# Expert-block kernel (retention layer plus mixture of experts): bf16 copies of down moved, turn of h one product later

## The chip, the cores and the metric

One Trainium2 chip, all 8 of its cores; each core works on one of the 8 sequences, with no exchange between them. The metric is device time in microseconds of the slowest core.

## What is computed

x is 8 x 2048 x 1024 in float32, one 2048 x 1024 sequence for each core. Cut to what matters:

```
xn = layernorm(x)
# retention: 16 heads of 64, decay mask, no softmax
scores = (xn Wq)(xn Wk)^T * decay / 8 ;  o = scores (xn Wv)
s = groupnorm(o over channels-of-head x positions) @ Wout
# mixture of experts on the same xn: 16 experts, 4 of them for each token
w, idx = top 4 of sigmoid(xn @ router^T) in the best 2 of 4 groups, scaled
y_e = (silu(xn @ w_gate[e]^T) * (xn @ w_up[e]^T)) @ w_down[e]^T     # 1024 -> 512 -> 1024
out = x + s * silu(sum over the token's experts of w_e * y_e)
```

## The kernel before

The program is written engine by engine, with semaphores by hand. `arena` is one SBUF tensor and `parena` one PSUM tensor, so the profile shows those two names for nearly everything; lines tell the operations apart.

**First stage, 32 steps.** Four groups of 512 positions by eight head pairs. Each step projects q and k (L496 is q, L505 is k), turns k (L515), makes scores, outputs and state increments (L526, L538, L544, L557), and with them, on some steps, a half of v (L442) and the turn of a normed 128-row tile of x (L435). In steps 4 to 11 TensorE also makes the router's logits, `route(k)` for k = 0 to 7 at L461, one after every step's k projection, in order on TensorE. `route(k)` reads the k-th 128-row slice of x transposed (1 MB, float32), which SyncE fetches (`load_xt`, issue at L262) into two buffers; slice k is asked for when `route(k-2)` is done. SyncE issues the loads of x (L257) and the stores of normed x (L269) in between. The semaphore `t_R` counts the routes. VectorE then works out the routing through step 31.

**Second stage.** s = o Wout for 16 tiles of 128 positions (L680), with bias and evictions, while the table of tokens is made.

**Third stage, 79 expert blocks.** Tokens are sorted by expert in blocks of 128 slots. Blocks are worked on by `i` = 0 to 78; `s = i % 5` is the weight slot in SBUF and `r = i // 5`, and the block's number is `b = 16*s + r`: each of the five slots walks through 16 neighbouring blocks. GpSimd issues, for each block, an indirect DMA of gate and up together (`gate_up`, L345, 4 MB of float32 read, 2 MB of bf16 written), one of down (`down`, L353, 1 MB of bf16 out of the DRAM tensor `wdb`) and one gather of 128 rows of normed x (`rows`, L337, 256 KB). Where a block has the expert that its slot holds already, its indices lie out of bounds and the DMA moves nothing. A host calculation of the routing from the reference's inputs gives the blocks i at which a slot's weights change, besides 0 to 4. On core 0 they are 6, 12, 14, 20, ...; core 1: 13, 21, 22, 24, 25, 33, ...; core 2: 6, 13, 17, ...; core 3: 7, 9, 20, ...; core 4: 8, 11, 17, ...; core 5: 7, 16, 18, ...; core 6: 9, 18, ...; core 7: 11, 13, 20, ...; 14 or 15 of them on every core.

GpSimd's queue of issues, block i of its loop: wait for `up(i)`, issue `gate_up(i+5)`; wait for `down(i-1)`, issue `down(i+4)`; wait for the turn of rows i+2, issue `rows(i+10)`. All DMAs that GpSimd issues, direct and indirect, go through one DMA queue (q0 of the profile).

`wdb` is the bf16 form of the down weights. It is made by 16 DMAs from DRAM to DRAM (L328; each reads 2 MB of float32 and writes 1 MB of bf16), one for each expert: four are tied to `t_R` at 2, 4, 6 and 7, then, at `t_R` = 8, the load of Wout (L327) and the other twelve. `down(0)` waits for all 16 (semaphore `d_cv`).

TensorE, block i: `gate(i)` (L636), `up(i)` (L645), `down(i-1)` (L669), `h_turn(i)` (L657, four transposes of the 128 x 512 product h), `row_turn(i+2)` (L626, eight transposes of the gathered rows). VectorE: `h_mult(i)` (L1173, silu(gate) times up), `y_evict(i-1)` (L1185), `ht_evict(i)` (L1179). ScalarE: silu of gate (L1370), its half of y (L1378), for i-1 = 8, 74, 75 and 77 some issues of loads of x (L1361), then `row_evict(i+2)` (L1356). SyncE stores each block's y (256 KB, L301).

**Tail.** GpSimd gathers y with 64 indirect DMAs (L413), four for each of 16 tiles; TensorE sums them with diagonal weights (L739), ScalarE and VectorE finish, SyncE stores.

The functions that the diff touches:

Of the kernel before, what the change touches and what calls it, by code (L numbers as in the profile page):

```python
# [36 lines left out]
NE = 16  # L37
NK = 8
NI = 32
NB = 79  # L40
NS = 5
# [25 lines left out]
def build_program():  # L67
# [18 lines left out]
    with contextlib.ExitStack() as es:  # L86
# [19 lines left out]
        def bank(b, w=512, o=0):  # L106
            return PS[:, b * 512 + o:b * 512 + o + w]
# [13 lines left out]
        wdn = [ab(o + 4096, 2048) for o in slot]  # L121
# [186 lines left out]
        @block.gpsimd  # L308
        def _(gpsimd):
            gpsimd.wait_ge(d_x[0], 16)  # L310
            gpsimd.dma_start(out=wqk[0], in_=wqk_d[0:128, :]).then_inc(d_wqk[0], 16)
            for i in range(2):
                gpsimd.dma_start(out=wv[:, i * 4096:(i + 1) * 4096],
                                 in_=wv_d[:, i * 4096:(i + 1) * 4096]).then_inc(d_wv[i], 16)
            for hp in range(1, NP):
                if hp >= 3:
                    gpsimd.wait_ge(t_q, hp - 2)
                gpsimd.dma_start(out=wqk[hp], in_=wqk_d[hp * 128:(hp + 1) * 128, :]).then_inc(d_wqk[hp], 16)
            for i in range(4):
                gpsimd.memset(xb[i].bitcast(F32), 0.0).then_inc(p_ini, 1)  # L320

            for e in range(NE):
                if e < 4:
                    gpsimd.wait_ge(t_R, (2, 4, 6, 7)[e])
                if e == 4:
                    gpsimd.wait_ge(t_R, NK)
                    gpsimd.dma_start(out=wout, in_=wout_d).then_inc(d_wo, 16)  # L327
                gpsimd.dma_start(out=wdb_d[e * 128:(e + 1) * 128, :],  # L328
                                 in_=wd_d[e * 128:(e + 1) * 128, :]).then_inc(d_cv, 16)

            lim_x = gpsimd.to_reg(L - 1)
            lim_w = gpsimd.to_reg(NE * 128 - 1)

            def rows(i):
                r, s = i // NS, i % NS
                b = PER * s + r
                gpsimd.indirect_dma_start(  # L337
                    out=xb[i % 8], out_offset=None, in_=xn_d,
                    in_offset=bass.IndirectOffsetOnAxis(ap=TOK[:, b:b + 1], axis=0),
                    bounds_check=lim_x, oob_is_err=False).then_inc(d_xb[i % 8], 16)  # L340

            def gate_up(i):
                r, s = i // NS, i % NS
                b = PER * s + r
                gpsimd.indirect_dma_start(  # L345
                    out=wgu[s], out_offset=None, in_=wgu_d,
                    in_offset=bass.IndirectOffsetOnAxis(ap=IDX[:, b:b + 1], axis=0),
                    bounds_check=lim_w, oob_is_err=False).then_inc(d_gu[s], 16)

            def down(i):  # L350
                r, s = i // NS, i % NS
                b = PER * s + r
                gpsimd.indirect_dma_start(  # L353
                    out=wdn[s], out_offset=None, in_=wdb_d,
                    in_offset=bass.IndirectOffsetOnAxis(ap=IDX[:, b:b + 1], axis=0),
                    bounds_check=lim_w, oob_is_err=False).then_inc(d_wd[s], 16)

            gpsimd.wait_ge(v_idx, 1)

            gpsimd.wait_ge(t_V, 2 * NT)  # L360
            for q in range(8):
                gpsimd.wait_ge(d_xs[q], 32)
            gate_up(0)

            gpsimd.wait_ge(t_k, 24)
            gpsimd.wait_ge(t_inc, 24)
            gpsimd.wait_ge(t_o, 24)
            gate_up(1)
            gpsimd.wait_ge(d_cv, 16 * NE)
            down(0)  # L370
            down(1)

            gpsimd.wait_ge(t_k, NI)
            gpsimd.wait_ge(t_inc, NI)
            gpsimd.wait_ge(t_o, NI)
            gate_up(2)
            down(2)
            for i in range(4, 8):
                if i == 7:
                    gpsimd.wait_ge(t_br, 2)  # L380
                gpsimd.memset(xb[i].bitcast(F32), 0.0).then_inc(p_ini, 1)
            gate_up(3)
            down(3)
            gpsimd.wait_ge(v_tok, 1)
            gpsimd.wait_ge(p_ini, 8)
            for i in range(8):
                rows(i)

            gpsimd.wait_ge(v_wj, 1)
            gpsimd.wait_ge(t_tab, 4)  # L390
            gate_up(4)
            down(4)
            for i in range(2):
                gpsimd.wait_ge(t_xt, i + 1)
                rows(i + 8)
            for i in range(NB):
                if i + NS < NB:
                    gpsimd.wait_ge(t_u, i + 1)
                    gate_up(i + NS)
                if i >= 1 and i + NS - 1 < NB:  # L400
                    gpsimd.wait_ge(t_y, i)
                    down(i + NS - 1)
                if i + 10 < NB:
                    gpsimd.wait_ge(t_xt, i + 3)
                    rows(i + 10)
            for q in range(4):
                gpsimd.wait_ge(d_ys[q], 16 * ((NB - q + 3) // 4))
            gpsimd.wait_ge(t_y, NB)
            for t in range(NT):
                if t >= NG:  # L410
                    gpsimd.wait_ge(t_z, t - NG + 1)
                for j in range(4):
                    gpsimd.indirect_dma_start(  # L413
                        out=yg[t % NG][j], out_offset=None, in_=y_d,
                        in_offset=bass.IndirectOffsetOnAxis(ap=SLI[:, t * 4 + j:t * 4 + j + 1], axis=0)
                    ).then_inc(d_yg[t % NG], 16)

        @block.tensor
        def _(tensor):
# [299 lines left out]

            tensor.wait_ge(v_s, 2 * NT - 2)  # L720
            for i in range(NB + 1):
                if i < NB:
                    gate(i)
                    up(i)
                if i >= 1:
                    down(i - 1)
                if i < NB:
                    h_turn(i)
                if i + 2 < NB:
                    row_turn(i + 2)  # L730

            def z_sum(t):
                tensor.wait_ge(d_yg[t % NG], 64 * (t // NG + 1))
# [18 lines left out]
        def _(vector):  # L752
# [449 lines left out]
                    vector.memset(STT[0][:, 0:1], 0.0).then_inc(v_wj, 1)  # L1202

            for i in range(NB + 1):
                if i < NB:
                    h_mult(i)
                if i >= 1:
                    y_evict(i - 1)
                if i < NB:
                    ht_evict(i)  # L1210

            def diagonals(t):
                if t >= 2:
# [24 lines left out]
        def _(scalar):  # L1238
# [126 lines left out]
            for i in range(NB + 1):  # L1365
                if i < NB:
                    scalar.wait_ge(t_g, i + 1)
                    if i >= 2:
                        scalar.wait_ge(v_h, i - 1)
                    scalar.activation(sgf[i % 2], bank(0), AF.Silu).then_inc(a_sg, 1)  # L1370
                if i >= 1:
                    u = i - 1
                    scalar.wait_ge(t_y, u + 1)
# [12 lines left out]
                    if u == 77:  # L1386
                        scalar.wait_ge(t_xt, NB)
                        load_x(3)
                if i + 2 < NB:
                    row_evict(i + 2)  # L1390

            for t in range(NT):
                scalar.wait_ge(t_z, t + 1)
# [80 lines left out]
```

## Time and profile before

| what | us |
|---|---|
| median of 3 runs (lowest, highest) | 991.74 (989.4, 998.68) |
| the profiled execution, device time | 983.96 |
| its span, first to last instruction, slowest core (core 1) | 982.4 |
| spans of the other cores | 947.4 to 980.1 |
| TensorE busy on core 1 | 834.2 (85%) |
| block loop on core 1: start of the first `gate`, end of the last `down` | 378.4, 877.7 |

The profiled execution took 1.6 us more than the span of its slowest core, and 7.8 us less than the median run. Rows of the trace give times from the start of that core's span.

### The profile page before, as it was taken

The numbers are of one execution on the slowest core, as the hardware profiler recorded it, in microseconds if no ns is written. First come the engines' busy times: TensorE is split into PE (matmuls) and PEld (weight loads), VectorE is DVE, ScalarE is ACT, GpSimd is POOL, SyncE is SP. The second block draws the span as 40 slices with busy tenths as digits, with TensorE's granted clock in tenths as the row PEclk, the third lists the DMA queues.
The fourth block names the chain that finished last, engine by engine and source line by source line (L and its number), as shares of the span: only waits on it lengthen the run. The fifth ranks groups of instructions, "written<-read, shape, count | busy, mean of one in ns | idle before, by whom it ended". The sixth has DMA issues, their size and how long they took to land.

```text
span 982.4 us, 16773 instructions; the slowest of 8 cores (947.4 to 982.4 us)
## 1 busy us (share of the span) xinstructions
PE 834.2 (85%) x5320; PEld 409.7 (42%) x5320; DVE 396.2 (40%) x878; ACT 339.5 (35%) x585; POOL 324.5 (33%) x340
## 2 busy tenths in 40 slices
PE   3969795888997999999995899989999999953554
PEld 2434342444443444555542455545555555421111
DVE  3246562555676874323221222323222323223455
ACT  3335453454565002334331233323333334311111
POOL 1000002000001106455542345435554554107884
PEclk9979997999998999999997899989999999987677
DMA  8997997999999948567799583985938755988986
GB/s 185 228 256 200 183 216 139 124 108 108 110 121 166 235 110 171 155 120 227 142 247 203 197 184 119 166 233 126 250 105 174 148 163 121 228 327 238 284 274 231
DMA packets 59234, 179.83 MB, mean 183 GB/s; under 512 B 24076, under 2 KB 24460, under 8 KB 52368
## 3 DMA queue, kind: packets, MB, share of 16 engines
q0 software_dynamic: 36544, 118.58, 63.4%
q1 hardware_dynamic: 19872, 50.69, 14.9%
q10 hardware_dynamic: 2736, 9.50, 2.6%
q8 instruction: 47, 0.77, 0.3%
q14 instruction: 35, 0.29, 0.1%
HBM read 528.90 MB, written 50.07 MB: 589 GB/s over the span
## 4 chain that ended last, share of the span: by engine, by line
PE 62%; DMA 18%; POOL 7%; issue 5%; DVE 5%; ACTq 1%; ACT 0%; DVEq 0%; SPq 0%; POOLq 0%
PE parena L636 13%; PE parena L645 12%; PE parena L669 12%; DMA arena<-wgu,arena 7%; POOL arena L413 7%; PE parena L680 5%; DMA arena<-xT 5%; PE parena L496 4%; PE parena L442 4%; PE parena L505 3%; PE parena L626 3%; DMA arena<-mq 3%; DMA arena<-wv 2%; PE parena L657 2%; ACTq L1361 1%
## 5 line engine op out<-in xcount | busy, mean ns | idle before, releaser
L345 POOL DMA_INDIRECT arena<-wgu,arena x79 | 78.2, 990 | 305.1 <-PE parena L645 167.8
L636 PE MATMUL parena<-arena 128*128 128x512 bf16 x632 | 155.4, 390 | 21.1 <-DMA arena<-wgu,arena 21.1
L1173 DVE TENSOR_TENSOR arena<-arena,parena 128x512 bf16<-128x512 f32 x79 | 54.4, 688 | 288.0 <-PE parena L645 272.1
L645 PE MATMUL parena<-arena 128*128 128x512 bf16 x632 | 151.4, 383 | 0.0
L669 PE MATMUL parena<-arena 128*128 128x512 bf16 x632 | 149.3, 379 | 1.3 <-DVE arena L1179 1.3
L1378 ACT CAST arena<-parena 128x512 bf16<-128x512 f32 x79 | 46.3, 586 | 220.3 <-PE parena L669 220.3
L1356 ACT COPY arena<-parena 128x1024 bf16<-128x1024 bf16 x79 | 80.0, 1012 | 78.5 <-PE parena L626 59.3
L353 POOL DMA_INDIRECT arena<-wdb,arena x79 | 78.0, 988 | 70.7 <-PE parena L626 47.1
L337 POOL DMA_INDIRECT arena<-xn,arena x79 | 79.3, 1003 | 62.6 <-DVE arena L1023 39.2
L645 PEld LDWEIGHTS parena<-arena 128*128 128x128 bf16 x632 | 62.5, 99 | 77.1 <-issue 4.3
L636 PEld LDWEIGHTS parena<-arena 128*128 128x128 bf16 x632 | 59.7, 100 | 81.3 <-issue 28.1
L669 PEld LDWEIGHTS parena<-arena 128*128 128x128 bf16 x632 | 61.8, 98 | 75.8 <-issue 1.9
L739 PE MATMUL parena<-arena 128*128 128x512 bf16 x128 | 47.0, 533 | 50.6 <-DMA arena<-y,arena 43.8
L413 POOL DMA_INDIRECT arena<-y,arena x64 | 70.6, 1103 | 52.9 <-DMA y<-arena 35.9
L1185 DVE CAST arena<-parena 128x512 bf16<-128x512 f32 x79 | 54.6, 691 | 75.1 <-PE parena L669 75.1
L1370 ACT ACTIVATE arena<-parena 128x512 f32<-128x512 f32 x79 | 47.2, 597 | 84.4 <-PE parena L636 84.4
L442 PE MATMUL parena<-arena 128*128 128x512 bf16 x256 | 62.4, 393 | 8.5 <-DVE arena L823 8.5
L496 PE MATMUL parena<-arena 128*128 128x512 bf16 x256 | 64.4, 396 | 5.4 <-issue 3.3
L505 PE MATMUL parena<-arena 128*128 128x512 bf16 x256 | 62.6, 389 | 2.7 <-issue 2.7
L680 PE MATMUL parena<-arena 128*128 128x512 bf16 x256 | 57.7, 379 | 1.7 <-DVE arena L1130 1.2
L739 PEld LDWEIGHTS parena<-arena 128*128 128x128 bf16 x128 | 14.6, 122 | 83.0 <-issue 78.8
L626 PE MATMUL parena<-arena 128*128 128x128 bf16 x632 | 48.2, 219 | 0.0
(138 smaller groups left out, 858.6 us busy)
## 6 DMA issues: line engine op xcount, KB each, us to landing
y<-arena SPq DMA_DIRECT2D x79, 256.0 KB, 5.1
wdb<-wd POOLq DMA_DIRECT2D x16, 1024.0 KB, 60.3
arena<-x ACTq DMA_DIRECT2D x18, 512.0 KB, 13.8
arena<-xT SPq DMA_DIRECT2D x8, 1024.0 KB, 21.0
out<-arena SPq DMA_DIRECT2D x16, 512.0 KB, 4.4
arena<-x SPq DMA_DIRECT2D x14, 512.0 KB, 13.2
arena<-wqk POOLq DMA_DIRECT2D x8, 512.0 KB, 12.6
xn<-arena SPq DMA_DIRECT2D x16, 256.0 KB, 20.6
```

The lines of the kernel that those rows point to most:

```text
L337: gpsimd.indirect_dma_start(out=xb[i % 8], out_offset=None, in_=xn_d, in_offset=bass.IndirectOffsetOnAxis(ap=TOK[:, b:b + 1], axis=0), bou ...
L345: gpsimd.indirect_dma_start(out=wgu[s], out_offset=None, in_=wgu_d, in_offset=bass.IndirectOffsetOnAxis(ap=IDX[:, b:b + 1], axis=0), bound ...
L353: gpsimd.indirect_dma_start(out=wdn[s], out_offset=None, in_=wdb_d, in_offset=bass.IndirectOffsetOnAxis(ap=IDX[:, b:b + 1], axis=0), bound ...
L413: gpsimd.indirect_dma_start(out=yg[t % NG][j], out_offset=None, in_=y_d, in_offset=bass.IndirectOffsetOnAxis(ap=SLI[:, t * 4 + j:t * 4 + j ...
L442: mm = tensor.matmul(bank(b), xnT[g % 2][:, k * 512 + c * 128:k * 512 + (c + 1) * 128], wv[:, h * 4096 + k * 512:h * 4096 + (k + 1) * 512] ...
L496: mm = tensor.matmul(bank(0), wqk[hp][:, k * 256:k * 256 + 128], xnT[g % 2][:, k * 512:(k + 1) * 512], start=(k == 0), stop=(k == NK - 1))
L505: mm = tensor.matmul(bank(1), wqk[hp][:, k * 256 + 128:(k + 1) * 256], xnT[g % 2][:, k * 512:(k + 1) * 512], start=(k == 0), stop=(k == NK ...
L636: mm = tensor.matmul(bank(0), xt[i % 2][:, k * 128:(k + 1) * 128], wgu[s][:, k * 512:(k + 1) * 512], start=(k == 0), stop=(k == NK - 1))
L645: mm = tensor.matmul(bank(1), xt[i % 2][:, k * 128:(k + 1) * 128], wgu[s][:, 4096 + k * 512:4096 + (k + 1) * 512], start=(k == 0), stop=(k ...
L669: mm = tensor.matmul(bank(4 + h), ht[i % 2][:, q * 128:(q + 1) * 128], wdn[s][:, q * 1024 + h * 512:q * 1024 + (h + 1) * 512], start=(q == ...
L680: mm = tensor.matmul(bank((0, 6)[t % 2] + h), oo[t][:, k * 128:(k + 1) * 128], wout[:, k * 1024 + h * 512:k * 1024 + (h + 1) * 512], start ...
L1356: scalar.copy(xt[i % 2], bankb(2)).then_inc(a_x, 1)
```

## The change

Four edits. The copies of down: none before `t_R` = 8; then Wout, then ten copies; the other six are issued one behind each of the blocks 0 to 5 of GpSimd's loop, after that block's three fetches. `down` reads the float32 weights `wd` (2 MB instead of 1 MB, cast by the DMA) for the first 15 blocks (r < 3) and `wdb` from then on; the wait for all 16 copies moves from ahead of `down(0)` to ahead of `down(15)`, which GpSimd issues in block 11. The order on TensorE becomes gate(i), h_turn(i-1), up(i), row_turn(i+2), down(i-1). VectorE takes ht_evict(i-1) first, and ScalarE takes row_evict(i+2) ahead of its half of y and ahead of the loads of x.

```diff
-            for e in range(NE):
-                if e < 4:
-                    gpsimd.wait_ge(t_R, (2, 4, 6, 7)[e])
-                if e == 4:
-                    gpsimd.wait_ge(t_R, NK)
-                    gpsimd.dma_start(out=wout, in_=wout_d).then_inc(d_wo, 16)
+            gpsimd.wait_ge(t_R, NK)
+            gpsimd.dma_start(out=wout, in_=wout_d).then_inc(d_wo, 16)
+
+            def convert(e):
                 gpsimd.dma_start(out=wdb_d[e * 128:(e + 1) * 128, :],
                                  in_=wd_d[e * 128:(e + 1) * 128, :]).then_inc(d_cv, 16)
+            for e in range(NE - 6):
+                convert(e)
...
-                    out=wdn[s], out_offset=None, in_=wdb_d,
+                    out=wdn[s], out_offset=None, in_=wd_d if r < 3 else wdb_d,
...
             gate_up(1)
-            gpsimd.wait_ge(d_cv, 16 * NE)
             down(0)
...
                 if i >= 1 and i + NS - 1 < NB:
                     gpsimd.wait_ge(t_y, i)
+                    if i + NS - 1 == 3 * NS:
+                        gpsimd.wait_ge(d_cv, 16 * NE)
                     down(i + NS - 1)
                 if i + 10 < NB:
                     gpsimd.wait_ge(t_xt, i + 3)
                     rows(i + 10)
+                if i < 6:
+                    convert(NE - 6 + i)
...
             for i in range(NB + 1):                       # TensorE
                 if i < NB:
                     gate(i)
+                if i >= 1:
+                    h_turn(i - 1)
+                if i < NB:
                     up(i)
-                if i >= 1:
-                    down(i - 1)
-                if i < NB:
-                    h_turn(i)
                 if i + 2 < NB:
                     row_turn(i + 2)
+                if i >= 1:
+                    down(i - 1)
...
             for i in range(NB + 1):                       # VectorE
+                if i >= 1:
+                    ht_evict(i - 1)
                 if i < NB:
                     h_mult(i)
                 if i >= 1:
                     y_evict(i - 1)
-                if i < NB:
-                    ht_evict(i)
...
                     scalar.activation(sgf[i % 2], bank(0), AF.Silu).then_inc(a_sg, 1)
+                if i + 2 < NB:                            # ScalarE
+                    row_evict(i + 2)
                 if i >= 1:
...
-                if i + 2 < NB:
-                    row_evict(i + 2)
```

## Rows read from the trace of the kernel before

**Rows 1.** The page: busy tenths of core 1 in 40 slices of 24.6 us.
```profile
PE   3969795888997999999995899989999999953554
...
DMA  8997997999999948567799583985938755988986
```

**Rows 2.** Chain of waits of core 1, `up` in two neighbouring blocks: start us, us, what.
```profile
391.58 1.73 PE parena L645 x8
...
397.43 1.73 PE parena L645 x8
```

**Rows 3.** Waits of core 1: who waited for whom, us in total, times, longest us.
```profile
PE parena L636 <- DMA arena<-wgu,arena: 21.1, 4, 11.4
...
PE parena L461 <- DMA arena<-xT: 14.4, 3, 10.0
...
POOL arena L353 <- DMA wdb<-wd: 10.4, 1, 10.4
...
PE parena L657 <- DVE arena L1173: 5.9, 3, 3.5
```

**Rows 4.** Fetches of xT (L262), core 1, issued at 92.6, 100.5 and 133.1 us.
```profile
DMA to landing us min/median/max: 7.3/7.3/7.3
...
DMA to landing us min/median/max: 20.5/20.5/20.5
...
DMA to landing us min/median/max: 24.9/24.9/24.9
```

**Rows 5.** TensorE's timeline, core 1, behind the wait for the last slice of xT.
```profile
158.13 1.94 PE L461 MATMUL parena<-arena 128*32 128x512 f32 x8 [9.98 <-DMA arena<-xT]
...
161.32 2.98 PE L442 MATMUL parena<-arena 128*128 128x512 bf16 x8
```

**Rows 6.** Copies of down (L328), core 1: fifth (issued 161.2), last two (166.4, 166.9).
```profile
DMA to landing us min/median/max: 29.2/29.2/29.2
...
DMA to landing us min/median/max: 120.6/125.0/129.3
```

**Rows 7.** Core 1: down (L353) issued at 298.3, gate and up (L345) at 316.4.
```profile
DMA to landing us min/median/max: 28.2/28.2/28.2
...
DMA to landing us min/median/max: 22.5/22.5/22.5
```

**Rows 8.** Core 1: gather of rows (L337) issued at 496.5; then TensorE's timeline there.
```profile
DMA to landing us min/median/max: 37.0/37.0/37.0
...
532.37 3.46 PE L636 MATMUL parena<-arena 128*128 128x512 bf16 x8 [11.41 <-DMA arena<-wgu,arena]
```

**Rows 9.** Windows, core 1: stretch and its us; busy us; granted clock, DMA share, GB/s.
```profile
166.00:284.00 118.00, 104.32 (x875) 53.30 (x873) 67.29 (x215) 61.70 (x140) 1.42 (x3) 0.97 1.01 115
...
376.00:401.00 25.00, 23.88 (x147) 12.18 (x146) 6.62 (x12) 7.63 (x11) 12.89 (x13) 1.00 0.97 211
475.00:548.00 73.00, 55.68 (x320) 27.53 (x319) 15.40 (x27) 19.76 (x27) 26.78 (x27) 0.89 1.00 228
403.00:430.00 27.00, 27.00 (x163) 13.66 (x162) 7.53 (x13) 9.38 (x13) 13.61 (x14) 1.00 0.30 82
```

**Rows 10.** Timeline near the end of the blocks, core 1.
```profile
856.75 7.91 ACTq L1361 DMA_DIRECT2D arena<-x  x6
...
867.43 0.58 PE L657 MATMUL parena<-arena 128*128 128x128 bf16 x4 [3.54 <-DVE arena L1173]
```

**Rows 11.** Spans and granted clock of three other cores.
```profile
core 0: 961.2 us, clock 0.932
...
core 3: 968.9 us, clock 0.936
...
core 7: 980.1 us, clock 0.939
```

**Rows 12.** Core 7: last `down` product, then its tail's first long wait (chain of waits).
```profile
860.47 1.90 PE parena L669 x8
...
898.55 16.31 another core or an unknown queue
```

More of the change, by code:

```diff
@@ L723, in _ @@
                     gate(i)
+                if i >= 1:
+                    h_turn(i - 1)
+                if i < NB:
                     up(i)
+                if i + 2 < NB:
+                    row_turn(i + 2)
                 if i >= 1:
                     down(i - 1)
-                if i < NB:
-                    h_turn(i)
-                if i + 2 < NB:
-                    row_turn(i + 2)
             def z_sum(t):
@@ L1370, in _ @@
                     scalar.activation(sgf[i % 2], bank(0), AF.Silu).then_inc(a_sg, 1)
+                if i + 2 < NB:
+                    row_evict(i + 2)
                 if i >= 1:
@@ L1388, in _ @@
                         load_x(3)
-                if i + 2 < NB:
-                    row_evict(i + 2)
             for t in range(NT):
```

## The prediction

> **What bounds the kernel now.** I read the page's slices first. TensorE's row shows 9 over most of the span and falls at slices 5 and 6 (123 to 172 us), at two or three places in the expert blocks, and in the tail; the DMA row stands at 9 from 172 to 344 us, where TensorE hardly suffers, and goes down to 4 to 8 behind it [rows 1]. Then the chain of waits in the blocks: one block is 397.43 - 391.58 = 5.85 us of products and turns with no gap [rows 2]. So a reordering of TensorE's work gains nothing in an undisturbed block; only waits can be saved. The table of waits names them: 14.4 us for slices of xT in stage one, 21.1 us for gate and up weights in the blocks, 5.9 us of `h_turn` for `h_mult`; GpSimd's 10.4 us for the copies fall ahead of `down(0)` and end at 297 us, some 80 us before a block needs anything, so they cost nothing [rows 3].
>
> **The copies leave stage one.** The slice of xT asked for at 92.6, just as the first copy started, landed in 7.3 us; those at 100.5 and 133.1, with copies running, took 20.5 and 24.9 [rows 4]. A slice may take two steps, about 16 us, before TensorE waits. Without copies I expect 5 to 10 us and no wait: 14.4 us back. Behind the waits the clock was low: the 8 matmuls of v that take 1.73 us at 2.4 GHz took 2.98 [rows 5]; with the same at the wait before it, 2 to 4 us more. Bounds: 0 (if the stores and loads of x in the same queue were the brake) and 19; I take 16, near the sum, because every core shows 13.4 to 14.9 us of this wait. All that follows on core 1 moves from its present time to 16 us earlier: t_R = 8 at 144, the block loop at 362.
>
> The Trainium skill ("DMA: Bandwidth & Descriptors", Queues, rings and completion order) has each DMA engine take turns between queues packet by packet, so that a copy in GpSimd's queue halves what SyncE's gets without stopping it. By that, the slices come back to their undisturbed landing; the rows on the landings agree with it.
>
> **Ten copies behind the router.** The fifth copy landed at 161.2 + 29.2 = 190.4 us and the last, 11 copies on, at 166.9 + 129.3 = 296.2 [rows 6]: one copy holds the queue for 105.8/11 = 9.6 us. Wout and ten copies then end near 144 + 20 + 96 = 260 us, before the first weight fetch (268): hidden, as before. The 10.4 us wait goes, worth nothing.
>
> **The price of a fetch.** Down 1 landed at 298.3 + 28.2 = 326.5 and gate and up 2, next in the queue, at 316.4 + 22.5 = 338.9 [rows 7]: gate and up take 12.4 us. The two gate-ups and two downs behind the last copy took 326.5 - 296.2 = 30.3, which leaves 2.75 us for a bf16 down. A float32 down reads twice as much; bounds 2.75 (no dearer) and 6.2 (half of gate and up, which it resembles in form); I take 6.2.
>
> **The queue is served in order.** A gather of only 256 KB, issued at 496.5 behind weight fetches, landed 37.0 us later, at 533.5, with the gate that had waited 11.41 us for the fetch ahead of it starting at 532.4 [rows 8]. So whatever stands ahead of a weight fetch in GpSimd's queue delays it by its whole length.
>
> **Six copies beside the first blocks.** This decides. At the loop's start, 378.4, the queue still holds rows, `gate_up(4)` and `down(4)`; the DMA share is 0.97 until 401 and 0.30 from 403 [rows 9]. The queue is thus free 22.6 us after the start, in the changed kernel 22.6 + 3.4 = 26 us after. The six copies are issued by 40 us after the start and stand in line. With four gate-up/down pairs (60.6 us by the prices above) filling 72 of the 73 us from 475 to 548, where some nine blocks' rows and y's ran too, rows and y cost 11.4/9 = 1.3 us for a block [rows 9]. Blocks start at 5.85i - 1.5 after the loop's start (block 0 has no `down`).
>
> Core 7 (new weights at blocks 11 and 13): six copies 6 x 9.6 = 57.9, rows of 6.3 blocks 8.2; `gate_up(11)` is reached at 26 + 57.9 + 8.2 = 92.1 and lands at 104.5. Gate 11 is due at 62.8: a stall of 41.7 us, plus 2.5 for the low clock behind it (3.46 against 1.73 us for one gate, as in [rows 8], and part of an up). `gate_up(13)` lands 6.2 + 12.4 + 1.3 later, 124.4, due 118.7: 5.7. Together 49.9.
> Core 1 (block 13): copies and rows to 94.7, landed 107.1, due 74.5: 32.6 + 2.5 = 35.1.
> Core 3 (7 and 9): `gate_up(7)` stands behind two copies: 26 + 19.3 + 3.0 + 12.4 = 60.7, due 39.4: 21.3 + 2.5; `down(7)` behind the third, 4.7; `gate_up(9)` behind the fourth, 101.3 against 79.6: 21.7 + 2.5; `down(9)` 4.8. Together 57.5.
> Core 0 (6, 12, 14), in the same way: 15.9 + 2.5, 4.8, 31.5 + 2.5, 5.7: 62.9.
> GpSimd's new wait ahead of `down(15)` in block 11 holds `rows(21)` and the fetches behind it; but on these cores the stall outlasts or ends with the copies, so it is met or has 10 us of slack. It adds 0; if the copies took 12 us each it would add some 5.
>
> The Trainium skill (the same page, Two DMAs through the same engine are not ordered) says that descriptors of a queue start in order but are pipelined, so a fetch may overlap the copy's end. Against a queue served strictly in turn that could free the last microsecond or two of each copy; the 9.6 us, a distance from landing to landing, has it in already.
>
> **The turn of h and ScalarE's order.** Blocks stay at 5.85 us: same instructions. Of the 5.9 us of `h_turn` waits, 1.1 us at block 0 goes on every core. Near the end, six loads of x kept ScalarE 7.91 us and `h_turn` waited 3.54 [rows 10]; one product later and with `row_evict` ahead, I take 3 of the remaining 4.8 us on core 1 and 0 on others, where such waits are smaller. Bounds 0 and 5.9; if `h_turn` between two products cost as a new stall what it took (0.22 us x 79), 17 us more; nothing in the rows speaks for that.
>
> **The sum**, each from its own span [rows 11], less 16, plus the stalls, less what it had there already (1.1 at block 0 on each; core 3 also 1.7 at gate 9, core 0 0.5): core 7: 980.1 - 16 + 49.9 - 1.1 = 1012.9. Core 3: 968.9 - 16 + 57.5 - 2.8 = 1007.6. Core 0: 961.2 - 16 + 62.9 - 1.6 = 1006.5. Core 1: 982.4 - 16 + 35.1 - 1.1 - 3 = 997.4. Cores 2, 4, 5 and 6 end below 995. Core 7's tail is the long one, 980.1 - 862.4 = 118 us with a wait of 16.3 us for something outside the core [rows 12], against 982.4 - 877.7 = 105 on core 1, which comes last now; as the last core it should lose some 5 us of that. So three cores end near 1008: +25.6 us on the 982.4 of now, 1009.6 for an execution like the one profiled (983.96). That one lay 7.8 us below the median; 991.7 + 25.6 = 1017.
>
> **Rivals.**
> A, the copies do not delay the fetches (they overlap, or idle DMA time between them is used): the DMA share in the first blocks is only 0.30 [rows 9], which speaks for it; the gather of 37 us [rows 8] and the even 9.6 us steps speak against. Then 16 + 3 + 1 are gained on core 1: 991.7 - 19 = 973 (core 7: 963). This is the other side. Its price is the time that one copy holds the queue, its place core 7's block 11: with copies of c us the stall is about 26 + 6c + 5 + 12.4 - 62.8 = 6c - 19.4, with 7.1 of the other terms 6c - 12.3, and 980.1 - 16 + 6c - 12.3 passes today's 982.4 at c = 5.1 us. Below that the change is faster, at 9.6 it is slower.
> B, copies are held but shorter in the blocks, where cores are spread in time and share DRAM less: c about 5. By the sum in A core 7 ends at 981 or 982, core 3 near it: 991, within 1%.
> C, as forecast, but xT does not speed up (SyncE's own queue is the brake): 1017 + 16 = 1033.
> D, as forecast, and copies are longer than 9.6 us because other cores' weight fetches share DRAM: at 12 us, 6 x 2.4 = 14 more on core 7, and GpSimd's wait of block 11 becomes the bound: 1017 + 19 = 1036.
>
> **Chances.** Forecast 0.56, its own range 1000 to 1030. A 0.14, B 0.12, C 0.09, D 0.09. The range that holds 8 in 10 takes in B, the forecast, C and most of D, and leaves A out: 979 to 1038. About 1% is what a measurement of this kernel can tell from no change; slower by more than that: 0.56 + 0.09 + 0.09 = 0.74; same 0.12; faster 0.14.
>
> **What would show it.** In the changed kernel's trace: no TensorE wait for xT, and its landings under 10 us; the loop starts some 16 us earlier; TensorE waits for gate and up rise from 21.1 us on core 1 to over 50, with one of about 33 us at block 13 (core 7: 42 us at block 11); the last six copies land at even steps of about 10 to 12 us, the last some 90 us into the loop; `h_turn` waits near zero; blocks at 5.85 us. Wrong if the last copies land early or the fetches of blocks 6 to 13 land within 20 us of their issue (A or B), or if a block takes longer than 5.85 us.

## The result, and the profile after

The changed kernel takes 1028.16 us (median of 4 runs, 1022.3 the lowest) against 990.57 for the kernel before (median of 4); the ratio is 1.042, 95% interval 1.026 to 1.058: slower by about 4%. Some executions of any of these kernels run in a slower state, with a lower clock on one die: the medians here and below count them, the ratios and intervals leave them out, and the execution shown below is one of them by its clocks (median 0.923 on cores 0 to 3, 0.934 on cores 4 to 7), though at 1022.3 us it was the shortest. The forecast was 1017 with a range of 979 to 1038, so direction and range held and the size is 11 us short. In this execution, cores 0 to 3 had tails of 115 to 126 us where two kernels below with nearly the same stalls have 105 to 112; the runs do not show why.

The page of the changed kernel: header and the slices (25.5 us each) that answer to [rows 1].

```profile
span 1020.7 us, 16769 instructions; the slowest of 8 cores (961.2 to 1020.7 us)
...
PE   3999999998799893433997999989999999943354
...
DMA  9997579996996799999299923993839762977685
```

TensorE no longer dips in the first stage. (In [rows 1], counted from 0, its low slices there are 4, from 98 to 123 us, with 7, and 6, from 147 to 172 us, with 5; slice 5 shows 9, other than the prediction says.) Instead it falls to 3 or 4 tenths in slices 15 to 18 (counted from 0), from 383 to 485 us, which is blocks 6 to 11 on core 3, while the DMA row stands at 9. The loss has a place.

First, the stage that gained. The fetches of xT on core 1 (L262), issued at 89.0, 97.0 and 106.6 us, answer to [rows 4]; then the first and last start of the route's products.

```profile
L262 SPq DMA_DIRECT2D arena<-xT x1: 327/327/327, 89.0 to 89.0; - x1
DMA to landing us min/median/max: 5.7/5.7/5.7
...
DMA to landing us min/median/max: 6.6/6.6/6.6
...
DMA to landing us min/median/max: 6.0/6.0/6.0
...
L466 PE MATMUL parena<-arena x64: 592/605/617, 75.2 to 133.7; 128*32 128x512 f32 x64
```

(The last row is of core 7.) The slices land in some 6 us instead of 20 to 25, and no core waits for xT. From the first to the last route product it is 58.5 or 58.6 us on every core, against 73.1 to 75.8 before.

Then the stage that lost. The timeline of core 3, `gate` (L641) at blocks 7, 9 and 11:

```profile
404.72 3.57 PE L641 MATMUL parena<-arena 128*128 128x512 bf16 x8 [15.97 <-DMA arena<-wgu,arena]
...
451.33 3.57 PE L641 MATMUL parena<-arena 128*128 128x512 bf16 x8 [26.55 <-DMA arena<-wgu,arena]
...
481.99 3.57 PE L641 MATMUL parena<-arena 128*128 128x512 bf16 x8 [12.17 <-DMA arena<-wgu,arena]
```

Blocks 7 and 9 fetch new weights on core 3; block 11 fetches nothing. It waits all the same, because its empty fetch stands in the queue behind the sixth copy. The total of these waits on core 3, with those of `down` (L674), against 21.3 and none before:

```profile
PE parena L641 <- DMA arena<-wgu,arena: 70.1, 8, 26.6
...
PE parena L674 <- DMA arena<-wd,arena: 4.9, 2, 2.9
```

The queue itself can be followed on core 7. Its six copies beside the blocks (L326) and one empty fetch (L347), issue and landing:

```profile
L326 POOL DMA_DIRECT2D wdb<-wd x1: 572/572/572, 347.3 to 347.3; - x1
DMA to landing us min/median/max: 25.0/25.0/25.0
...
L326 POOL DMA_DIRECT2D wdb<-wd x1: 569/569/569, 377.0 to 377.0; - x1
DMA to landing us min/median/max: 52.3/52.3/52.3
...
L347 POOL DMA_INDIRECT arena<-wgu,arena x1: 1038/1038/1038, 360.9 to 360.9; - x1
DMA to landing us min/median/max: 36.8/36.8/36.8
```

The first copy landed at 372.3 and the sixth at 429.3, 88.7 us into the loop: five steps in 57.0 us, 11.4 each, rows and y's included, where the sum had (57.9 + 8.2)/6 = 11.0. The fetch of `gate_up(8)`, which moves no bytes, was issued at 360.9 and landed at 397.7, just behind the third copy (359.4 + 38.1 = 397.5). A DMA that moves nothing waits for all that stands ahead of it in the queue.

How the spans are made up, from the first and last start of `gate` and `down` in each trace (us):

| core | loop starts, before / after | loop's length, before / after | predicted change of length |
|---|---|---|---|
| 0 | 368.3 / 345.0 | 482.4 / 546.7 (+64.3) | +61.3 |
| 1 | 378.4 / 351.3 | 498.9 / 524.3 (+25.4) | +31.0 |
| 3 | 370.6 / 349.6 | 492.3 / 551.5 (+59.2) | +54.7 |
| 7 | 385.4 / 340.6 | 476.6 / 533.9 (+57.3) | +48.8 |

Cores 2, 4, 5 and 6, which the sum did not work out, have loops 42 to 69 us longer. On core 3, the slowest: 968.9 - 21.0 + 59.2 + 13.6 (tail) = 1020.7.

### The profile page after: what moved, and what is told of

It reads as the page before. It is cut to its first block, busy times and chain, and to the rows that moved or that the text cites. A ratio compares the mean times of both kernels' runs of the same rounds, so it can differ in the third digit from the quotient of the medians.

```text
span 1020.7 us, 16769 instructions; the slowest of 8 cores (961.2 to 1020.7 us)
## 1 busy us (share of the span) xinstructions
PE 833.3 (82%) x5320; PEld 409.7 (40%) x5320; DVE 403.0 (39%) x878; ACT 340.0 (33%) x585; POOL 322.0 (32%) x340
## 4 chain that ended last, share of the span: by engine, by line
PE 57%; DMA 18%; another core or an unknown queue 15%; issue 4%; DVE 4%; ACT 2%; POOL 0%; DVEq 0%; SPq 0%; ACTq 0%; POOLq 0%
DMA arena<-wgu,arena 13%; PE parena L641 12%; PE parena L650 11%; PE parena L674 10%; PE parena L501 5%; PE parena L510 4%; PE parena L447 4%; PE parena L631 3%; DMA arena<-wv 2%; DMA arena<-mq 2%; PE parena L746 2%; PE parena L662 1%; ACT arena L1404 1%; PE parena L531 1%
## 5 line engine op out<-in xcount | busy, mean ns | idle before, releaser
L641 PE MATMUL parena<-arena 128*128 128x512 bf16 x632 | 158.6, 396 | 70.1 <-DMA arena<-wgu,arena 70.1
L347 POOL DMA_INDIRECT arena<-wgu,arena x79 | 78.8, 997 | 329.3 <-PE parena L650 184.9
L674 PE MATMUL parena<-arena 128*128 128x512 bf16 x632 | 149.3, 379 | 6.3 <-DMA arena<-wd,arena 4.9
L641 PEld LDWEIGHTS parena<-arena 128*128 128x128 bf16 x632 | 63.0, 101 | 151.3 <-issue 83.1
L1186 DVE COPY arena<-parena 128x512 bf16<-128x512 bf16 x79 | 33.6, 425 | 180.4 <-PE parena L662 162.8
L1192 DVE CAST arena<-parena 128x512 bf16<-128x512 f32 x79 | 54.7, 692 | 115.3 <-PE parena L674 113.9
L746 PE MATMUL parena<-arena 128*128 128x512 bf16 x128 | 46.3, 531 | 65.9 <-DVE arena L1223 33.7
L355 POOL DMA_INDIRECT arena<-wdb,arena x64 | 63.2, 988 | 78.7 <-PE parena L674 77.5
L418 POOL DMA_INDIRECT arena<-y,arena x64 | 67.1, 1049 | 56.2 <-DMA y<-arena 30.4
L674 PEld LDWEIGHTS parena<-arena 128*128 128x128 bf16 x632 | 58.5, 98 | 63.1 <-issue 6.7
L650 PEld LDWEIGHTS parena<-arena 128*128 128x128 bf16 x632 | 59.5, 99 | 57.8 <-issue 3.0
L510 PE MATMUL parena<-arena 128*128 128x512 bf16 x256 | 63.3, 392 | 0.0
L746 PEld LDWEIGHTS parena<-arena 128*128 128x128 bf16 x128 | 14.9, 124 | 97.3 <-issue 93.4
## 6 DMA issues: line engine op xcount, KB each, us to landing
xn<-arena SPq DMA_DIRECT2D x16, 256.0 KB, 10.5
```

Source lines behind the costliest of these rows:

```text
L347: gpsimd.indirect_dma_start(out=wgu[s], out_offset=None, in_=wgu_d, in_offset=bass.IndirectOffsetOnAxis(ap=IDX[:, b:b + 1], axis=0), bound ...
L355: gpsimd.indirect_dma_start(out=wdn[s], out_offset=None, in_=wd_d if r < 3 else wdb_d, in_offset=bass.IndirectOffsetOnAxis(ap=IDX[:, b:b + ...
L418: gpsimd.indirect_dma_start(out=yg[t % NG][j], out_offset=None, in_=y_d, in_offset=bass.IndirectOffsetOnAxis(ap=SLI[:, t * 4 + j:t * 4 + j ...
L510: mm = tensor.matmul(bank(1), wqk[hp][:, k * 256 + 128:(k + 1) * 256], xnT[g % 2][:, k * 512:(k + 1) * 512], start=(k == 0), stop=(k == NK ...
L641: mm = tensor.matmul(bank(0), xt[i % 2][:, k * 128:(k + 1) * 128], wgu[s][:, k * 512:(k + 1) * 512], start=(k == 0), stop=(k == NK - 1))
L650: mm = tensor.matmul(bank(1), xt[i % 2][:, k * 128:(k + 1) * 128], wgu[s][:, 4096 + k * 512:4096 + (k + 1) * 512], start=(k == 0), stop=(k ...
```

## The experiments

The theory: one queue, served in the order of issue; the loss is the time that the six copies hold it ahead of weight fetches, the gain is what early copies took from stage one, the turn of h is worth nothing. The rivals: the order on TensorE costs or gains in every block; the copies cost only by the wait ahead of `down(15)`, or by their volume wherever they stand; the loop starts earlier by luck. Each group of runs below shared a chip with runs of the kernel before, whose median is given.

**The order of the products alone.**

```diff
                 if i < NB:
                     gate(i)
-                    up(i)
-                if i >= 1:
-                    down(i - 1)
+                if i >= 1:
+                    h_turn(i - 1)
                 if i < NB:
-                    h_turn(i)
+                    up(i)
                 if i + 2 < NB:
                     row_turn(i + 2)
+                if i >= 1:
+                    down(i - 1)
...
```

The loops of VectorE and ScalarE are the changed kernel's as well.

> The kernel before with only the new order on TensorE, VectorE and ScalarE; the copies as before. Theory (blocks are full at 5.85 us, only waits of h_turn can be saved): 0 to 5 us faster than before, ratio 0.995 to 1.0, block distance still 5.85 us, waits of h_turn for h_mult near 0 instead of 5.9 us. Rival (the new order matters in every block): 79 times a few tenths, so 10 us or more either way, ratio under 0.99 or over 1.01.

980.68 us against 979.66; ratio 1.000 (0.996 to 1.005). The chain of waits on core 1 shows two neighbouring blocks:

```profile
392.02 1.73 PE parena L645 x8
...
397.87 1.73 PE parena L645 x8
```

5.85 us, as in [rows 2]; `h_turn` waits for `h_mult` are gone from the table of waits, and yet the time stays: the few microseconds that could be saved are less than the interval of 0.5% tells.

**The order undone in the changed kernel.**

```diff
                 if i < NB:
                     gate(i)
-                if i >= 1:
-                    h_turn(i - 1)
-                if i < NB:
                     up(i)
+                if i >= 1:
+                    down(i - 1)
+                if i < NB:
+                    h_turn(i)
                 if i + 2 < NB:
                     row_turn(i + 2)
-                if i >= 1:
-                    down(i - 1)
...
```

> The changed kernel with the order of TensorE, VectorE and ScalarE put back. Theory (the copies make all of the loss): the time of the changed kernel, 1028, within 6 us. Rival (the order costs in stalls, as h_turn now waits behind a gate that waits for weights): 10 us or more below 1028.

1018.43 us against 979.66; ratio 1.037 (1.023 to 1.051). In microseconds this is 9.7 below 1028, outside my 6 and next to the rival's 10. But the kernel before was 10.9 us faster here too (979.66 against 990.57), and in ratio the two agree within both intervals, which leave room for an effect of 1 or 2% either way. The loops are closer evidence: with the order undone they are between 2.5 us shorter and 9.3 longer than in the changed kernel, 9.3 longer on core 3. Core 3 again: gate 7 waits 20.4 us, gate 9 22.0, gate 11 9.8. So the order does not make the stalls, and undoing it does not cure them.

**Four copies back in stage one.**

```diff
+            for e in range(4):
+                gpsimd.wait_ge(t_R, (2, 4, 6, 7)[e])
+                convert(e)
             gpsimd.wait_ge(t_R, NK)
             gpsimd.dma_start(out=wout, in_=wout_d).then_inc(d_wo, 16)
-            for e in range(NE - 6):
+            for e in range(4, NE - 6):
                 convert(e)
```

> The changed kernel with four of its ten early copies tied to the routes again, as before; six stay in the blocks. Theory (early copies delay xT, and loads and stores of x, by some 17 us in steps 4 to 11 and some 5 to 10 us behind them): the block loop starts 20 to 27 us later than in the changed kernel, stalls in the loop are the same, so about 1050. Rival (loop start moved for another reason, such as an execution's luck in its first 80 us): loop start within 5 us, about 1030.

1039.12 us against 979.66; ratio 1.057 (1.043 to 1.072). The routes take 63.4 to 77.5 us again and the loop starts at 354.6 to 372.6, against 340.6 to 351.3. Stalls in the loop stay (72.3 us of gate waits on core 3). Core by core the loop starts 5 to 24 us later than in the changed kernel, where I expected 20 to 27: on three cores the routes came out only 63 to 69 us long, so that early copies do not always bite to the full. The time missed the 1050 of the expectation for the same reason. Against the changed kernel the ratio rises by 0.015, some 15 us, but the two intervals overlap; it is the routes and the starts that show the effect.

**All 16 copies behind the router.**

```diff
-            for e in range(NE - 6):
+            for e in range(NE):
                 convert(e)
...
-                if i < 6:
-                    convert(NE - 6 + i)
```

> The changed kernel with all 16 copies behind the router and none in the blocks; float32 down for the first 15 blocks stays. Theory (one queue, served in order, 9.6 us for a copy): the copies end near 134 + 20 + 154 = 310 to 320 us, the five weight pairs and the first rows behind them near 400, so the loop starts some 50 us later than in the changed kernel (345) and then has no stalls at blocks 6 to 13: 1010 to 1030. Rival (the copies only share bandwidth and do not hold up what is behind them): the loop starts near 345 and has no early stalls, about 975.

1004.65 us against 979.66, with no interval on record: slower than the kernel before by some 2.5%, faster than the changed one, and 5 us below my range. The loop starts at 387.5 to 394.6 us on all cores, 36 to 53 later than in the changed kernel, and up to block 11 core 3 has one gate wait, 5.2 us at block 9, in place of 54.7 at blocks 7, 9 and 11:

```profile
L639 PE MATMUL parena<-arena x632: 376/379/634, 390.7 to 879.1; 128*128 128x512 bf16 x158
...
446.80 3.44 PE L639 MATMUL parena<-arena 128*128 128x512 bf16 x8 [5.19 <-DMA arena<-wgu,arena]
...
PE parena L639 <- DMA arena<-wgu,arena: 21.2, 4, 8.6
```

The sum of gate waits is that of the kernel before (21.3), and so nearly is the loop, 495.5 us. The changed kernel differs from this one in nothing but the place of six copies, and its loop is 33 to 76 us longer on all eight cores. The copies hold up what stands behind them, wherever that is. But the price is not the same at both places: on core 3 they delay the start by 41.1 us here, 6.9 for each copy, and lengthen the loop by 56.0 there, 9.3 for each.

**How much for one copy.** Four kernels without any use of the copies: `down` is float32 in every block, and the wait ahead of `down(15)` is gone (where copies are made, GpSimd waits for them before the tail's gathers). They differ in the number of copies, which nothing reads: none; ten behind the router; ten and three beside blocks 0 to 2; ten and six.

```diff
-                    out=wdn[s], out_offset=None, in_=wd_d if r < 3 else wdb_d,
+                    out=wdn[s], out_offset=None, in_=wd_d,
...
-                    if i + NS - 1 == 3 * NS:
-                        gpsimd.wait_ge(d_cv, 16 * NE)
...
-                if i < 6:
-                    convert(NE - 6 + i)
+                if i < 3:
+                    convert(10 + i)
```

None at all: 

> The changed kernel with no copies at all: down is fetched as float32 for every block, cast by the DMA. Theory (the copies in the queue make the loss; a float32 down costs about 3.4 us of queue more than a bf16 one, at 14 or 15 weight changes after the first five, and shows only where fetches bunch): loop start as in the changed kernel (about 347), loop as long as before or up to 10 us longer, so 955 to 970 against 980 of the kernel before. Rival (the bf16 form is needed in the blocks, as float32 reads clog the queue): gate waits over 40 us, 990 or more.

Ten, none beside the blocks: 

> As the one without copies, but the ten copies behind the router are made (nothing reads them). Theory: they end near 260 us, before the first weight fetch is of use, so within 4 us of the one without copies, 955 to 970. Rival (copies beside the first stage slow the projections): 10 us or more above it.

Ten and three: 

> As the one with ten copies, and three more beside blocks 0 to 2 (nothing reads them). Theory (queue in order): on core 3 gate 7 still waits behind two copies, some 16 to 20 us, gate 9 behind one more, some 10 to 15 us instead of 27; slowest core 20 to 30 us above the run with ten copies and none beside the blocks. Rival (the loss comes from the wait for all copies ahead of down 15, which is not in this kernel): equal to that run.

Ten and six: 

> As before, with all six copies beside blocks 0 to 5, and no wait for them ahead of down 15. Theory: the stalls of the changed kernel, gates 7, 9 and 11 of core 3, about 55 us of loop above the run with ten copies and none beside the blocks; 1015 to 1030. Rival (the wait ahead of down 15 makes a good part): 15 us or more below the changed kernel.

| copies behind the router, beside the blocks | us (before: 984.52) | ratio, interval | gate waits, core 3 |
|---|---|---|---|
| 0, 0 | 979.28 | 1.002 (0.998 to 1.006) | 32.3 |
| 10, 0 | 979.61 | 1.002 (0.996 to 1.008) | 34.2 |
| 10, 3 | 1006.04 | 1.028 (1.021 to 1.036) | 55.4 |
| 10, 6 | 1035.93 | 1.058 (1.051 to 1.066) | 82.2 |

Three copies beside the blocks cost 26.4 us and the next three 29.9: (1035.93 - 979.61)/6 = 9.4 us for each, near the 9.6 us of one copy in the queue. That the two agree so closely is in part chance: from no such copies to six, the loop grew by 10.1 us for each copy on core 3, 9.4 on core 0 and 6.3 on core 1. Ten behind the router cost nothing that can be told (0.3 us, with intervals of 0.6%). The wait ahead of `down(15)` is not the cause. This kernel's time alone does not prove it, as it lacks that wait but has float32 downs in all later blocks, which cost something too. But in the changed kernel's trace no core's GpSimd waits for the copies at all, and gates 7, 9 and 11 of core 3 wait 54.7 us together in both. In this last kernel:

```profile
413.67 3.57 PE L640 MATMUL parena<-arena 128*128 128x512 bf16 x8 [20.66 <-DMA arena<-wgu,arena]
...
458.02 3.57 PE L640 MATMUL parena<-arena 128*128 128x512 bf16 x8 [23.31 <-DMA arena<-wgu,arena]
...
488.31 3.57 PE L640 MATMUL parena<-arena 128*128 128x512 bf16 x8 [10.75 <-DMA arena<-wgu,arena]
```

Three of these four expectations missed in the time. With ten and six I had 1015 to 1030 us; the 1035.93 lie 56 above the run with ten, as expected, but that run was itself too low in my forecast. I had 955 to 970 us for the kernels without copies beside the blocks, which came out level with the kernel before, since the loop starts near 345 and float32 downs were to lengthen it by 10 us at most. The loop became 26.0 us longer on core 3 (518.3 against 492.3), 34.7 on core 0 and 7 to 21 on the others. With none, core 3 shows:

```profile
PE parena L635 <- DMA arena<-wgu,arena: 32.3, 6, 9.4
...
PE parena L668 <- DMA arena<-wd,arena: 10.5, 6, 3.5
```

Gate waits are 11.0 us longer than before and `down` waits 10.5, together 21.5 of the 26.0. One of these waits, 9.4 us, is at block 9, with no copy in the queue at all; so not all of gate 9's wait in the changed kernel is owed to the copies. What stage one gives is spent on the float32 downs.

**The six copies spread out.**

```diff
-                    out=wdn[s], out_offset=None, in_=wd_d if r < 3 else wdb_d,
+                    out=wdn[s], out_offset=None, in_=wd_d if r < 7 else wdb_d,
...
-                if i < 6:
-                    convert(NE - 6 + i)
+                if i in (0, 5, 10, 15, 20, 25):
+                    convert(10 + (0, 5, 10, 15, 20, 25).index(i))
```

> The changed kernel with its six copies spread out: beside blocks 0, 5, 10, 15, 20 and 25 instead of 0 to 5; down float32 for the first 35 blocks, the wait for all copies ahead of down 35. Theory (a fetch is asked for four blocks, 23 us, ahead and takes 12.4, so one copy of about 10 us ahead of it just fits, six do not): early stalls shrink from about 55 to 15 us on core 3; start of the loop near 347; 965 to 980, so 0.985 to 1.0 of the kernel before. Rival (the volume of the copies costs, wherever they stand): 1010 or more.

**The same with twelve behind the router, four beside blocks 0, 5, 10 and 15, bf16 from block 25.**

> As the one with six spread copies, but 12 copies behind the router and four beside blocks 0, 5, 10 and 15, bf16 down from block 25 on. Theory: two more copies behind the router fall mostly into the queue's idle time at 240 to 250 and 320 to 335 us, so the loop starts 0 to 10 us later and loses 10 to 20 us less in stalls: 960 to 975. Rival (the first stage has no room left, as with all 16 there): loop start 15 us or more later than 347 and no gain over the other.

1030.36 us with six (1012.60 to 1037.30) and 1011.14 with four, against 988.66; ratios 1.025 (1.009 to 1.040) and 1.016 (1.008 to 1.024). I expected 980 at most and was wrong: the times lie where the rival had them. Core 3's loop is 545.7 us with the six spread, against 551.5 with the six in a row. On core 3, gates 7 and 9 with the six spread:

```profile
420.32 3.57 PE L641 MATMUL parena<-arena 128*128 128x512 bf16 x8 [13.56 <-DMA arena<-wgu,arena]
...
441.19 3.41 PE L641 MATMUL parena<-arena 128*128 128x512 bf16 x8 [7.29 <-DMA arena<-wgu,arena]
```

20.9 us in place of 42.5 there, but gate waits over the whole loop are still 63.3 against 70.1, with three of 13.8, 15.4 and 5.9 us between 500 and 585 us. That the rival is right is not shown, however: with the copies the float32 downs were stretched too, from the first 15 blocks to the first 35, and no run tells the two apart. On core 3 one spread copy cost between (545.7 - 519.4)/6 = 4.4 us, if float32 in 35 blocks costs what it does in all (the loop with ten and none), and (545.7 - 492.3)/6 = 8.9, if it costs nothing (the loop before). What I had not weighed is the queue's load in the blocks of the kernel before. The window from 380 to 480 us on cores 0 and 3:

```profile
380.00:480.00 100.00, 98.92 (x601) 51.18 (x612) 28.95 (x52) 37.14 (x52) 50.55 (x52) 1.00 0.92 238
...
380.00:480.00 100.00, 98.29 (x608) 50.66 (x606) 28.88 (x51) 37.23 (x51) 50.61 (x51) 1.00 0.78 195
```

The DMA share is 0.92 and 0.78. [rows 9] had shown me 0.30, but over 27 us of core 1, whose first new weights come at block 13 (0.67 there in the window above). In the same 27 us core 0 had 0.73, and core 3, with new weights at blocks 7 and 9, had:

```profile
403.00:430.00 27.00, 25.29 (x156) 12.86 (x154) 7.53 (x13) 8.78 (x12) 12.83 (x13) 1.00 1.00 269
```

Over the whole loop (378 to 860 us) cores 0 and 3 have 0.76 and 0.72, so what a copy adds is seldom hidden for long.

**No copies beside the blocks, bf16 where the copies reach.** Slots 0 and 1 (with these inputs, experts 0 to 7) or 0 to 2 (experts 0 to 11) take down from bf16, the others from float32; `wdb` and the bounds of its fetches shrink to match. These two rest on that routing; inputs with other counts of tokens would need other sources.

```diff
-            for e in range(NE - 6):
+            for e in range(12):
                 convert(e)
...
-                    out=wdn[s], out_offset=None, in_=wd_d if r < 3 else wdb_d,
+                    out=wdn[s], out_offset=None, in_=wdb_d if s < 3 else wd_d,
...
+            gpsimd.wait_ge(d_cv, 16 * 12)
             down(0)
```

Eight copies: 

> No copies in the blocks: 8 copies behind the router (experts 0 to 7, all that the weight slots 0 and 1 meet with these inputs), awaited ahead of down 0; slots 0 and 1 take down from them, slots 2 to 4 as float32 in every block. Theory: against the kernel without copies, about 40% of the 19 down fetches are 3.7 us shorter, the loop of core 3 ends 5 to 10 us sooner: 968 to 976 where the kernel before is at 982. Rival (the float32 downs are not what lengthens the loop of the kernel without copies): equal to it, within 1% of before.

Twelve copies: 

> As the one with 8 copies, but 12 copies behind the router (experts 0 to 11) and slots 0 to 2 from them. Theory: bf16 for 60% of the downs, another 5 us of stalls less; the 12 copies end near 270 us and delay the first four weight pairs by up to 20 us, of which the queue's idle time ahead of the loop takes most: 962 to 974, the best of all. Rival (no room behind the router beyond ten copies): the loop starts 10 us later than with 8 copies and nothing is won.

984.63 and 977.56 us against 990.04; ratios 0.997 (0.992 to 1.003) and 0.991 (0.985 to 0.998). With eight I had 968 to 976 where the kernel before is at 982, a ratio of 0.994 at most, and missed: its ratio cannot be told from no change. Core 3's loop shrinks to 490.4 and 494.4 us, some 24 or more below the kernels with float32 everywhere, where I had expected 5 to 10; but on core 0, the slowest in both executions, it is 508.5 and 501.2, only 9 and 16 below. The loop starts, 341 to 356 us over the cores with eight and 339 to 354 with twelve, show no price of four more copies behind the router. What remains on core 3 with twelve:

```profile
PE parena L639 <- DMA arena<-wgu,arena: 23.2, 4, 11.3
```

about the 21.3 us of the kernel before. This version beats the changed kernel clearly and the one before by 0.9%, which is hardly more than a measurement of this kernel can tell.

## Why the prediction was right, and where it was off

**The six copies beside the blocks** decided, as forecast, by holding the queue: 9.4 us each on the slowest core by the series of 0, 3 and 6, where the sum had 9.6. On core 1 gate 13 started at 459.5, 33.7 us later than its undisturbed time in that loop (351.3 + 74.5); the sum had 32.6. On core 7 gate 11 came 43.3 us late; it had 41.7.

**Empty fetches** are the step that the sum left out. I let a block wait only where new weights arrive. But `gate_up` is issued for every block, and its semaphore moves only when the queue comes to it. So the stalls come earlier and in more pieces. Core 7, whose first new weights are at block 11, waits at every gate from 7 to 11 (4.4 and 4.2 us at 8 and 9); gates 7, 10 and 11 are:

```profile
386.06 3.27 PE L641 MATMUL parena<-arena 128*128 128x512 bf16 x8 [6.25 <-DMA arena<-wgu,arena]
...
420.69 1.89 PE L641 MATMUL parena<-arena 128*128 128x512 bf16 x8 [1.48 <-DMA arena<-wgu,arena]
446.72 3.57 PE L641 MATMUL parena<-arena 128*128 128x512 bf16 x8 [20.02 <-DMA arena<-wgu,arena]
```

The sign of one long wait failed by this: 20.0 us at block 11 of core 7 in place of 42, and on core 1 6.1 us at block 13 in place of 33, with 44.4 us of gate waits in all where I had over 50. Where a real fetch comes behind the last copy, as on cores 1 and 7, the total is the same. Where it doesn't, as on core 3, another 12.2 us and a cold gate come on top: the sum had gates 7 and 9 at 21.3 and 21.7, measured 16.0 and 26.6, and nothing at 11. Other terms were too large there (`down` waits of 4.9 us in place of 9.5), so that core 3's loop is only 4.5 us over the sum. The loops came out 3 to 9 us longer than predicted on cores 0, 3 and 7, and 6 shorter on core 1.

**Stage one** was undersized. Its routes alone gave 14.5 to 17 us, for which the sum's 16 was right. But the loop started 21 us earlier on core 3, and 18 to 45 on the others. A part lies between the last route and the first product with Wout: 155.6 us before, 149.2 after on core 3, 147.1 to 162.6 before and 143.9 to 149.2 after over all cores. With four copies back in stage one it is 147.8 to 155.6, so the early copies seem to slow this stretch too, by a few microseconds that the sum did not have. Some is luck: the first route began at 78 to 85 us in the execution before and at 73 to 81 after, ahead of any edit. What the rest is stays open.

**The float32 down's price in the queue** was right: on core 7 `down(0)` and `down(1)`, issued at 248.3 and 249.6, landed 31.4 and 36.6 us later (the row's least and most), at 279.7 and 286.2: 6.5 us apart, where the sum had 6.2. What it costs in the loop I got wrong, but only in an experiment's expectation: the changed kernel uses it for 15 blocks.

```profile
L355 POOL DMA_INDIRECT arena<-wd,arena x2: 986/988/990, 248.3 to 249.6; - x2
DMA to landing us min/median/max: 31.4/34.0/36.6
```

**The copies behind the router** were hidden, as said; the rival that copies do not delay what follows (A) fell with the kernel that has all 16 there. Its support, a DMA share of 0.30 in the first blocks, was read on core 1 alone. Rival B, copies of about 5 us, fell with the landings on core 7, 9.5 to 12.8 us apart; C with the landings of xT; D would have needed 12 us for a copy alone, where 11.4 was the step with rows and y's in it, and the wait ahead of `down(15)` added nothing.

**The slowest core** was forecast as core 7; it was core 3. Core 7 had 1012.9 us in the sum and took 983.3: its late start in the execution before (385.4) was largely luck, as it went to 340.6, and to 362.6 in the kernel with only the new order. Its tail, 118 us before, is 109. For core 3 the sum had 1007.6 and it took 1020.7: 5.0 less from the start, 4.5 more from the loop, 13.6 more from the tail, a term that the sum put at no change on core 3. With the same copies beside the blocks core 3's tail is 107.0 in the kernel with the order undone and 109.1 in the last of the series, so the copies do not account for the 13.6, and the reason stays open. The loops, then, were forecast within 9 us on all four cores, by the mechanism that the runs show. That the total came within 11 us is partly luck: a slowest core that was the wrong one, and errors of start and tail that cancel in part.

**Slips in the working** do not change the result: 6 x 9.6 is 57.6 and not 57.9, rival A counts 16 + 3 + 1 as 19, and TensorE's row in [rows 1] falls at slices 4 and 6, not at 5 and 6.

The rule of the Trainium skill that engines take turns between queues packet by packet ("DMA: Bandwidth & Descriptors", Queues, rings and completion order) fits this case in kind: SyncE's slices of xT slowed beside copies but kept coming, and GpSimd's own fetches stood behind them. The size that the prediction took from it does not fit: a halved rate would double a landing, and the slices went from 7.3 to 20.5 and 24.9 us [rows 4], to three times and more. What else slowed them is not shown.

## What to carry to other kernels

A transfer moved to where a queue looks idle must be priced on the core, and in the stretch, where that queue is fullest, and by what is issued behind it: here one copy of 9.6 us cost 9.4 us of kernel time when six stood in a row. Fetches that move nothing still wait their turn, so a queue with a long transfer in it stalls every consumer of an empty one. Before spreading a cost out, read the queue's share on the slowest core; here a quiet stretch of core 1 had 0.30 and the first hundred microseconds of core 0 had 0.92.

## What I had not expected of the hardware

Ten copies from DRAM to DRAM, at a DMA share near 1, cost the kernel nothing measurable once they start behind the last slice of xT (979.28 against 979.61 us), though with four of them ahead of it the block loop started 5 to 24 us later. And doubling down's read from 1 to 2 MB, some 3.5 us of queue at each of 14 or 15 later fetches, so about 50 us of transfers by my estimate, made the loop 26 and 35 us longer on cores 3 and 0, where more than half of it was not hidden, and 7 to 21 us longer on the others.
